# Gate times up inside a PSUM bank on VectorE, and finer waits ahead of the octonion down products

## The edit

In layer 3 Silu writes its result into the gate half of the PSUM bank that the matmuls filled, and VectorE multiplies it by `up_out` into the up half; GpSimd's product goes. The clip reads the up half. TensorE's next gate/up products wait for the clip in place of the scaling. The scale of the quantised input is made by two instructions of one column each. ScalarE runs one Exp on spare data before it waits for the logits of the last unit. In layer 1 the down products wait for chunk 8 first, and for chunks 9 and 10 ahead of their own matmuls.

```diff
+        def gate_side(n):
+            return gu_banks[n][:, 0:I3]
+
+        def up_side(n):
+            return gu_banks[n][:, I3:2 * I3]
...
             def silu_out(w):
                 v = h.lane[lane_of(w)]
                 act.wait_ge(s_guread, w + 1)
-                nc.scalar.activation(v.gt[:, :], v.gt[:, :], ACT.Silu).then_inc(s_sg, 1)
+                nc.scalar.activation(gate_side(lane_of(w)), v.gt[:, :], ACT.Silu).then_inc(s_sg, 1)
...
                 for key in due(slot, "small"):
                     e = 2 * key[1]
+                    if key[0] == len(UNITS) - 1:
+                        nc.scalar.activation(h.lane[1].iam[:, :], h.tileb[:, 0:1], ACT.Exp)
                     act.wait_ge(s_lg, SMALL[key] + 1)
...
-                for _, w in due(slot, "silu"):
-                    v = h.lane[lane_of(w)]
-                    pool.wait_ge(s_sg, w + 1)
-                    nc.gpsimd.tensor_tensor(v.gt[:, :], v.gt[:, :], v.ut[:, :], ALU.mult).then_inc(s_it, 1)
...
-                nc.vector.tensor_scalar(v.qscale[:, :], v.am[:, :], 1.0 / QMAX, 1e-8, ALU.mult, ALU.max).then_inc(s_sc, 1)
+                for m in range(2):
+                    ins = nc.vector.tensor_scalar(v.qscale[:, m:m + 1], v.am[:, m:m + 1], 1.0 / QMAX, 1e-8, ALU.mult, ALU.max)
+                ins.then_inc(s_sc, 1)
...
             def inter_scale(w):
-                v = h.lane[lane_of(w)]
+                n = lane_of(w)
+                v = h.lane[n]
+                dve.wait_ge(s_sg, w + 1)
+                nc.vector.tensor_tensor(up_side(n), gate_side(n), v.ut[:, :], ALU.mult).then_inc(s_it, 1)
                 dve.wait_ge(s_it, w + 1)
-                nc.vector.tensor_scalar(v.ib[:, :], v.gt[:, :], -10.0, 10.0, ALU.max, ALU.min).then_inc(s_ib, 1)
+                nc.vector.tensor_scalar(v.ib[:, :], up_side(n), -10.0, 10.0, ALU.max, ALU.min).then_inc(s_ib, 1)
...
             def down1(u, w):
                 o, t = OUT[1, w], w % GT
-                pe.wait_ge(s_hl1, F1C * (u + 1))
                 pe.wait_ge(s_oread, max(o - 1, GT * L0G))
                 for f in range(F1C):
+                    if f == 0 or f >= F1C - 2:
+                        pe.wait_ge(s_hl1, F1C * u + max(f, F1C - 3) + 1)
...
                 if n == 0:
-                    wait(pe, s_guread, emitted["gate_up"])
+                    wait(pe, s_ib, emitted["gate_up"])
```

## The program it belongs to

```python
# layer 1, after a per-row-group mixing of x:
gate = oct_ternary_linear(xp, w_gate)      # 512 -> 1360
up = oct_ternary_linear(xp, w_up)
h = silu(gate) * up
out = oct_ternary_linear(h, w_down)        # 1360 -> 512

# layer 3, after another mixing:
x_flat = x.reshape(-1, 512).astype(bfloat16)
qg, sg = dynamic_quant(x_flat, inv_gate)   # scale = max(max|x * inv| / 127, 1e-8), q = clip(round(x * inv / scale))
qu, su = dynamic_quant(x_flat, inv_up)
gate_out = (qg @ w_gate.T) * sg * s_wgate  # 512 -> 256
up_out = (qu @ w_up.T) * su * s_wup
inter = clip(silu(gate_out) * up_out, -10, 10).astype(bfloat16)
qi, si = dynamic_quant(inter, inv_inter)
out = (qi @ w_down.T) * si * s_wdown       # 256 -> 512
```

## Where the time went without the edit

| | |
|---|---|
| time, median of 3 runs | 1571.53 us (1571.34 to 1571.59) |
| profiled execution: its own time | 1577.89 us |
| profiled execution: span | 1575.9 us |
| TensorE (PE) busy | 1500.9 us, 95% of the span |
| VectorE (DVE) busy | 664.9 us, 42% |
| ScalarE (ACT) busy | 545.3 us, 35% |
| GpSimd (POOL) busy | 724.8 us, 46% |
| TensorE share of the chain that ended last | 87% |

### Its profile

One profiled execution on the slowest core, in us unless ns is written; L12 is line 12 of the kernel. 1 busy time (PEld: TensorE's weight loads), 2 busy tenths in 40 slices (PEclk: granted clock), 3 DMA queues, 4 the chain that ended last, 5 costly groups with the idle time before them and its releaser, 6 DMA issues.

```text
span 1575.9 us, 25958 instructions
## 1 busy us (share of the span) xinstructions
PE 1500.9 (95%) x10517; PEld 803.7 (51%) x10517; DVE 664.9 (42%) x1400; ACT 545.3 (35%) x919; POOL 724.8 (46%) x659
## 2 busy tenths in 40 slices
PE   5999999999999999999999999999999999989884
PEld 4454545545455454544454455555555555465652
DVE  3532323242413433411232336465564737465555
ACT  2325311221311111111152436454554636353643
POOL 1342334333242433324253556565666657564744
PEclk9999999999999999999999999999999999999996
DMA  8702214041230403216030001110201110000000
GB/s 232 213 18 88 82 51 112 14 123 37 70 82 7 123 15 96 56 49 183 31 81 15 3 6 28 41 25 15 54 20 43 24 41 17 15 23 16 14 21 27
DMA packets 108188, 87.09 MB, mean 55 GB/s; under 512 B 51728, under 2 KB 84096, under 8 KB 108071
## 3 DMA queue, kind: packets, MB, share of 16 engines
q1 hardware_dynamic: 99719, 81.41, 18.2%
q10 hardware_dynamic: 8352, 4.04, 1.0%
HBM read 57.08 MB, written 26.94 MB: 53 GB/s over the span
## 4 chain that ended last, share of the span: by engine, by line
PE 87%; DVE 5%; ACT 4%; issue 1%; POOL 1%; DMA 0%; ACTq 0%; SPq 0%; POOLq 0%; DVEq 0%
PE hidden_bank L1833 15%; PE outs_bank L1844 10%; PE outs_bank L1626 9%; PE outs_bank L1627 9%; PE outs_bank L1628 9%; PE hidden_bank L1626 7%; PE hidden_bank L1628 7%; PE hidden_bank L1627 7%; PE aux_bank L1661 4%; PE outs_bank L1930 2%; PE aux_bank L1626 2%; PE aux_bank L1627 2%; PE aux_bank L1628 2%; PE outs_bank L1916 1%; DVE abs_max L1456 1%
## 5 line engine op out<-in xcount | busy, mean ns | idle before, releaser
L1154 POOL TENSOR_TENSOR hidden_low<-hidden,hidden_high 128x512 f16<-128x512 f32 x128 | 151.4, 1183 | 468.0 <-DVE hidden_high L1599 468.0
L1032 ACT ACTIVATE hidden<-hidden_bank,b 128x512 f32<-128x512 f32 x128 | 88.0, 687 | 563.8 <-PE hidden_bank L1628 563.7
L1626 PE MATMUL hidden_bank<-condT_high,w_high 128*128 128x512 f16 (+2 forms) x520 | 195.1, 376 | 0.6 <-POOL condT_low L1081 0.4
L1627 PE MATMUL hidden_bank<-condT_low,w_high 128*128 128x512 f16 (+2 forms) x520 | 195.0, 376 | 0.0
L1628 PE MATMUL hidden_bank<-condT_high,w_low 128*128 128x512 f16 (+2 forms) x520 | 195.0, 376 | 0.0
L1626 PE MATMUL outs_bank<-w_high,hidden_high 128*128 128x512 f16 x512 | 194.1, 379 | 0.0
L1627 PE MATMUL outs_bank<-w_low,hidden_high 128*128 128x512 f16 x512 | 194.0, 379 | 0.0
L1628 PE MATMUL outs_bank<-w_high,hidden_low 128*128 128x512 f16 x512 | 194.0, 379 | 0.0
L1599 DVE CAST hidden_high<-hidden 128x512 f16<-128x512 f32 x128 | 55.4, 433 | 320.1 <-ACT hidden L1032 320.1
L1118 POOL TENSOR_TENSOR hidden_low<-hidden,hidden_high 128x512 f16<-128x512 f32 (+3 forms) x99 | 105.5, 1066 | 175.8 <-ACT hidden_high L963 175.5
L1833 PE MATMUL hidden_bank<-condT_high,oct_gate 128*128 128x512 f16 (+3 forms) x396 | 138.3, 358 | 8.4 <-ACT b_rows L950 7.4
(11 more groups left out here) (307 smaller groups left out, 2742.2 us busy)
## 6 DMA issues: line engine op xcount, KB each, us to landing
x_between<-x SPq DMA_DIRECT2D x8, 1024.0 KB, 4.3
x<-x_between SPq DMA_DIRECT2D x8, 1024.0 KB, 5.4
out<-x SPq DMA_DIRECT2D x32, 256.0 KB, 2.0
x<-in_x SPq DMA_DIRECT2D x7, 1024.0 KB, 5.7
row_bias<-cond_bias SPq DMA_DIRECT2D x22, 256.0 KB, 3.9
x_padded_low<-x_low SPq DMA_DIRECT2D x32, 130.0 KB, 2.5
stage<-in_L_ffn_inter_w SPq DMA_DIRECT2D x8, 512.0 KB, 8.1
stage<-in_L_ffn_output_w SPq DMA_DIRECT2D x8, 512.0 KB, 6.8
```

The source lines that it names most:

```text
L1032: nc.scalar.activation(h32[:, f % 2, :], hid_bank[f % 2][:, :], ACT.Gelu_apprx_tanh, bias=h.b1[:, f:f + 1], scale=1.0 / WS).then_inc(s_act ...
L1154: nc.gpsimd.tensor_tensor(hid[1][:, f % 3, :], h32[:, f % 2, :], hid[0][:, f % 3, :], ALU.subtract).then_inc(s_hl0, 1)
L1626: nc.tensor.matmul(out_ap, left[0], right[0], start=start and k == 0, stop=False)
L1627: nc.tensor.matmul(out_ap, left[0], right[1], start=False, stop=False)
```

## A guess before measuring

The prediction took TensorE, busy for 95% of the span, to bound the kernel. Its terms, 2.5 + 1.7 + 1.5 - 0.3 + 0.3, summed to 5.7 us saved, giving 1565.8 us with a range of 1560.5 to 1570.5.

## Timing with the edit

Change in run time: -0.6%.

| | before | after |
|---|---|---|
| median, runs on the same chip | 1571.59 us (1571.34 to 1574.13, 5 runs) | 1563.90 us (1561.17 to 1564.86, 5 runs) |
| ratio, 95% interval | | 0.994 (0.9926 to 0.9954) |
| profiled execution, its own time | 1577.89 us | 1564.86 us |
| profiled execution, span | 1575.9 us | 1563.1 us |

The kernel is faster by 7.7 us at the median. The profiled execution of before lies 6.3 us above the median of its runs, that of after 1.0 us above, so the 12.8 us between the two spans are not the gain. Two parts of the spread can be seen: 2.1 us come before the changed code begins, and further spells at half clock stand at other places in every execution.

What follows compares the result with a forecast made beforehand.

Steps and rivals of the forecast that it cites:

- The down products wait 2.7 us for the last low half, and 2.5 us of it will go.: Octonion layer: 18 of 22 down products now run before the last two chunks are needed, saving 2.5 us.
- A scale 0.3 to 0.4 us shorter takes 1.5 to 2 us of the waits for the rounded input.: Quantised layer before the last stretch: an earlier reciprocal cuts TensorE's input waits by 1.5 to 2 us, 1.7 in the sum.
- VectorE comes out 0.2 to 0.3 us a tile shorter, as the clip out of PSUM costs 0.4 and the product 0.45.: VectorE per quantised tile: product added at 0.45 us, clip and scale shortened, net 0.2 to 0.3 us less.
- At the end 1.5 us less, for tile 29's clip no longer stands behind two smoothing products on GpSimd, and the last scales are shorter.: Serial chain of tiles 29 to 31, last 60 us: an earlier clip and shorter scales save about 1.5 us.
- Two products in series give back 0.3 us.: End of the quantised layer: the last two products, one after the other on VectorE, cost 0.3 us.
- The early Exp brings 0.3 us.: ScalarE's chain loses a 1.28 us load, but VectorE mostly bounds that stretch, so the gain is 0.3 us.
- VectorE's new wait for Silu delays the hidden chunks.: Strongest opposing case: 0.15 us delay in each of some 30 slots, ending at 1576 us; chance of slower 0.04.

## Looking back

### Why the prediction was right, and where it was not

The forecast was 1565.8 us (1560.5 to 1570.5), faster; measured were 1563.9 us, ratio 0.994 (0.9926 to 0.9954).

The main cause of the outcome is two parts of the change, the finer wait ahead of the octonion down products and the scale in two one-column instructions. With these two alone the kernel took 1562.56 us against 1574.02 on the same chip, 0.9922 (0.991 to 0.9935), which is all of the gain or more. The product that moved to VectorE and the early Exp bring nothing that the times show beside the two. Some 2 us of theirs may be hidden there: with the time that TensorE lost at half clock taken off every run, the kernel with the two parts averages 1542.1 us, the changed one 1540.0 and the one before 1547.4 to 1547.6 (an estimate from the granted clock of each run).

- *The down products wait 2.7 us for the last low half, and 2.5 us of it will go.* Right in place, too small in size. The whole 2.72 us wait went, and with it 1.8 us in which TensorE ran at a granted clock of 0.50 behind the wait: the stretch of the octonion layer's first unit (785.7 to 874.6 us before) fell from 88.88 to 84.34 us. The kernel with the finer wait alone measured 0.9979 (0.997 to 0.9988), 3.3 us, and the changed kernel without it 0.9969 against 0.994. The sum priced an idle time by its length only. With 4.5 in place of 2.5 the forecast of 5.7 us would have been 7.7, which is what the medians show; as other terms were off too, that is partly luck.
- *A scale 0.3 to 0.4 us shorter takes 1.5 to 2 us of the waits for the rounded input.* Right in place, too small in size. The scale went from 0.659 us to twice 0.149, the wait that recurs in each of four units from 0.73 to 0.34, and with the scale alone changed the stretch of these units (874.6 to 1323.2 us before) was 1.60 us shorter. But one more such wait, of 0.84 us at 1351 us, went as a whole, and the kernel with the split scale alone measured 0.9962 (0.995 to 0.9975), about 6 us, where the sum had 1.7 and a share of 1.5 for the end. By its trace most of that lies in the last 250 us, and about half of it (2.9 us in the mean of the runs) is time at half clock.
- *VectorE comes out 0.2 to 0.3 us a tile shorter, as the clip out of PSUM costs 0.4 and the product 0.45.* The two prices were right (0.425 and 0.416). The sum was not, 0.12 us: the smoothing behind the clip, left out, rose from 0.677 to 0.855 us, because it now waits for GpSimd's operation in place of the steps ahead of it. That comes with the split scale: with the scale alone split it took 0.906 us, with the product alone moved 0.646.
- *At the end 1.5 us less, for tile 29's clip no longer stands behind two smoothing products on GpSimd, and the last scales are shorter.* The clip did move, and the end is shorter, but the scale does the larger part. In the last 250 us (from 1323.2 us on in the kernel before) the four kernels with the split scale take 246.1 to 248.3 us, the four with the two-column scale 249.2 to 252.7; with the half clock taken off it is 225.1 to 226.2 against 227.4 to 230.0. The product moved alone gave 0.9988 (0.9979 to 0.9997), 1.3 to 1.9 us. Beside the split scale it shows no gain there: the kernels with it are about 1 us longer than those without (248.32 against 247.29 with the finer wait, 247.30 against 246.14 without it), and with the half clock taken off 0.5 us longer and 1.1 us shorter, one trace each.
- *Two products in series give back 0.3 us.* Too small: from the scaling of the last tile's up to the reciprocal of its inner scale 4.50 us pass with the product on VectorE, 3.34 with it on GpSimd; 0.3 of the difference are the two clips out of PSUM.
- *The early Exp brings 0.3 us.* The 1.28 us load did leave its place ahead of the Exp. No run isolates it; together with the moved product it shows no gain in time beside the two main parts.
- *VectorE's new wait for Silu delays the hidden chunks.* It did not: with the product moved alone the stretch from 874.6 to 1323.2 us is 0.58 us shorter than before.

Open: whether the fewer half-clock spells of some kernels follow from their code or are chance, as the five runs of the changed kernel alone differ by nearly 8 us in them; what the moved product brings beside the split scale; and the early Exp by itself.

### What to carry to other kernels

A wait of TensorE can be worth more than its length, as slow matmuls may follow it: here 1.8 us behind one of 2.72 us, and nothing behind waits of 0.73 us. So look at the granted clock after the wait, too. Before two short times are compared, look at the granted clock of the runs: here it makes up 6.6 of the 12 us that one kernel gained. Among VectorE's steps look for tiny ones with a large mean and a small minimum; here such a step ended with GpSimd's operation each time, and one column in place of two, or a PSUM operand in place of an SBUF one, freed it. When one such step is freed, look at the next SBUF operation in line, which may wait for GpSimd in its place, as the smoothing did here.

### What was unexpected of the hardware

- A VectorE scale of 128x2 f32 took 0.17 us with GpSimd idle and 0.69 on average (up to 1.23) with GpSimd busy, always to the end of GpSimd's operation. The same as two of 128x1 took 0.149 each (0.143 to 0.155 over 62), busy or not.
- The clip of 128x256 f32 to bf16 took 0.28 us out of SBUF with GpSimd idle, 1.19 with it busy, and 0.42 out of PSUM in both cases. The Trainium skill says in "VectorE: DVE Perf Modes", section "Why PSUM operands drop a tier", that an operand in PSUM excludes the mode that needs both SBUF read ports; the slower but steady 0.42 us agrees.
- One wait of 2.72 us was followed by half clock (granted 0.50) in all four profiles that have it, 1.7 to 1.9 us of cost each (the first octonion unit took 88.75 to 88.91 us against 84.33 to 84.34 in the four without). From 866 to 1346 us of the kernel before, with one wait of 1.75 us and four of 0.73, the granted clock was 1.00.
- Two executions of one kernel differ in their half clock: over the five runs of the changed kernel it took 17 to 25 us of the span.
